# Ordering the picked tokens through HBM, value products one entry later in the prologue, last two heads exchanged

## What was changed

The ranks become row numbers: six indirect DMAs from GpSimd write the gated tokens to a tensor in HBM by rank, and SyncE loads the first 375 rows back as `h1`. `hot`, `pick` and the copy of the result by ScalarE are gone. The first load back and the load of batch 1 stand ahead of the table loads in SyncE's order. In the prologue the value products of an attention entry go behind the next entry's transposes; the first fetched unit of batch 0 moves into the prologue. The heads' order ends 7, 6, and head 7 of the last batch is placed among its last 30 slots. The slots that the planned order aims at are set anew.

```diff
+HEAD_ORDER = (0, 1, 2, 3, 4, 5, 7, 6)
...
-    s += [("G", ("hot", t), 1.2) for t in range(XT)]
-    s += [("T", ("pick", it), 1.31, ("hot", XT - 1)) for it in range(NT)] + [("A", ("h1",), .3)]
+    s += [("G", ("put", t), 1.3) for t in range(XT)]
...
+            end[...] = done + (2 * LANDING if name[0] == "put" else ...)      # LANDING = 2.5
...
-AHEAD = 17
-LATE = {"T": 0, "A": 3, "V": 0}
+AHEAD = 20
+LATE = {"T": 0, "A": 3, "V": 1}
...
+    lanes += [("fetch", 0, FETCH[len(unit_steps(0)):], ...) if kind == "first" else ...]
+    if kind == "last":
+        lanes += [("back", 0, head_steps(HEAD_ORDER[6]), SLOTS - 30, SLOTS - 8)]
...
-BACK_SLOTS = ((39, 66), (75, 98), (95, 107), (121, 131), (134, 165), (173, 191), (11, 40), (19, 29))
-KEEP_SLOTS = ((38, 49), (40, 69))
-FRONT_SLOTS = ((72, 73), (122, 191), (19, 75))
-TOP_SLOTS = ((76, 191), (0, 59))
-FETCH_SLOTS = ((6, 138), (124, 188))
+BACK_SLOTS = ((37, 64), (80, 103), (79, 94), (121, 131), (137, 168), (169, 185), (20, 42), (8, 22))
+KEEP_SLOTS = ((31, 32), (10, 17))
+FRONT_SLOTS = ((55, 56), (108, 177), (8, 64))
+TOP_SLOTS = ((68, 189), (0, 38))
+FETCH_SLOTS = ((8, 138), (131, 191))
...
-    lanes = [..., ("front", 1, deep[PARTS[1]:PARTS[2]])]
+    lanes = [..., ("front", 1, deep[PARTS[1]:PARTS[2]]), ("fetch", 0, unit_steps(0))]
...
+            def load_h1(b):
+                sp.wait_ge(ranked_put, 16 * XT * (b + 1))
+                after(sp, "front", "V", "h2", b=b - 1)
+                sp.dma_start(h1[:, :, :], ranked[0:PICKED, :].rearrange("(t p) f -> p t f", p=TP)).then_inc(h1_loaded, 16)
...
-            for i, h in enumerate(SUMMED):
-                load_table(sp, h, table_loaded[i])
...
+                if kind in ("first", "mid"):
+                    load_h1(b + 2)
+            load_h1(0)
             load_x(1)
+            for i, h in enumerate(SUMMED):
+                load_table(sp, h, table_loaded[i])
+            load_h1(1)
...
-            def hot_(b, t):
...
-                g.tensor_scalar(hot[:, t, :], ranks_row[:, :], rank[:, t:t + 1], None, ALU.is_equal).then_inc(fG, 1)
+            def put(b, t):
+                if t == 0:
+                    pool.wait_ge(*reached("front", "V", "ranks", b=b))
+                    pool.wait_ge(*reached("front", "G", "xg", b=b))
+                    wait(pool, h1_loaded, 16 * b)
+                g.indirect_dma_start(out=ranked[:, :], out_offset=bass.IndirectOffsetOnAxis(ap=rank[:, t:t + 1], axis=0),
+                                     in_=xg[:, t, :], in_offset=None).then_inc(ranked_put, 16)
...
-            def pick(b, it):
...
                     pe.wait_ge(*reached("front", "A", "p", gr, n - 1, b=b))
-                if n >= 2:
+                if n >= 2 and in_prologue(b, gr):
+                    pe.wait_ge(*reached("front", "A", "p", gr, n - 2, b=b))
+                elif n >= 2:
                     pe.wait_ge(*reached("front", "V", "pt_lo", gr, n - 2, b=b))
                     pv(b, gr, n - 2)
...
                     last = tr(pt_bank(b, gr, n)[0:TP, jt * TP:jt * TP + TP], prob[:, n % 2, jt * TP:jt * TP + TP], ident[0:TP, 0:TP])
                 last.then_inc(fT, 1)
+                if in_prologue(b, gr) and n:
+                    pe.wait_ge(*reached("front", "V", "pt_lo", gr, n - 1, b=b))
+                    pv(b, gr, n - 1)
...
-            def h1_(b):
-                act.wait_ge(*reached("front", "T", "pick", NT - 1, b=b))
...
-                    dve.wait_ge(*reached("front", "A", "h1", b=b))
+                    dve.wait_ge(h1_loaded, 16 * (b + 1))
```

More of the change, by code:

```diff
@@ L70, in select_steps @@
             if n < 12:
-                free = [("k", g)] if n < back else [("p", g, n - 1)] * (not deep) + [("pt_lo", g, n - 2)]
-                s += [("T", ("qk", g, n), (.4, .4, .16)[n % NT] + (.65 if n > 1 else 0.), *free)]
+                free = [("k", g)] if n < back else [("p", g, n - 2)] if deep else [("p", g, n - 1), ("pt_lo", g, n - 2)]
+                s += [("T", ("qk", g, n), (.4, .4, .16)[n % NT] + (.65 if n > 1 and not deep else 0.), *free)]
             if n:
-                s += [("T", ("pt", g, n - 1), .33, ("p", g, n - 1), ("pt_lo", g, n - 1 - back))]
+                s += [("T", ("pt", g, n - 1), .33 + (.65 if deep and n > 1 else 0.), ("p", g, n - 1), ("pt_lo", g, n - 2))]
             if n < 12:
@@ L82, in select_steps @@
                 s += [("V", ("pt_lo", g, n - 1), .46, ("ptc", g, n - 1))]
-        s += [("T", ("pv_end", g), 1.3, ("pt_lo", g, 11)), ("V", ("rz", g), .22)]
+        s += [("T", ("pv_end", g), .65 if deep else 1.3, ("pt_lo", g, 11)), ("V", ("rz", g), .22)]
         s += [("V", (what, g, pair), .17 if what == "o1_sum" else .12) for what in ("o1_sum", "o1") for pair in range(2)]
@@ L133, in head_steps @@
     s += [("T", ("knt", h), .35), ("A", ("knt", h), .36)]
-    if h % 2 == 0:
+    if HEAD_ORDER.index(h) % 2 == 0:
         s += [("T", ("q2", h // 2), .63), ("A", ("q2", h // 2), .36)]
@@ L139, in head_steps @@
     s += [("T", ("pv2", h), 1.31), ("V", ("rz2", h), .17), ("V", ("o2", h), .27)]
-    if h % 2:
+    if HEAD_ORDER.index(h) % 2:
         s += [("T", ("o2t", h // 2), .33), ("A", ("o2t", h // 2), .36), ("T", ("wo", h // 2), .65), ("V", ("acc", h // 2), .27)]
@@ L171 @@
 TOP = topk_steps(0) + topk_steps(1)
-BACK = [("G", ("keep_xn2",), .45), ("G", ("keep_h2",), .45)] + [x for h in range(HEADS) for x in head_steps(h)]
+BACK = [("G", ("keep_xn2",), .45), ("G", ("keep_h2",), .45)] + [x for h in HEAD_ORDER for x in head_steps(h)]
 def order(steps, engine):
     return [step[1] for step in steps if step[0] == engine]
-SEQ = {thread: {e: order(steps, e) for e in "TVAG"} for thread, steps in (("front", FRONT), ("top", TOP), ("back", BACK), ("fetch", FETCH))}
+SEQ = {thread: {e: [name for name in order(steps, e) if name[0] != "put"] for e in "TVAG"} for thread, steps in (("front", FRONT), ("top", TOP), ("back", BACK), ("fetch", FETCH))}
 COUNT = {(t, e): {name: i + 1 for i, name in enumerate(SEQ[t][e])} for t in SEQ for e in "TVAG"}
@@ L209, in needs @@
             h = name[1]
-            bank = ("o2", h - 1) if h % 2 else ("acc", (h // 2 - 1) % 4)
+            at = HEAD_ORDER.index(h)
+            bank = ("o2", HEAD_ORDER[at - 1]) if at % 2 else ("acc", (at // 2 - 1) % 4)
             return [("back", bank, -(h == 0)), ("dense", ("kv_copy", SUMMED.index(h)), 0) if h in SUMMED else ("fetch", ("kvg", UNIT.index((h, NT - 1))), 0)]
@@ L233, in lanes_of @@
     lanes = [("combo", n // NC, combo_steps(n), max(8 * n - 14, 0), 8 * n - 4) for n in range(1, NC + (kind != "last"))]
-    lanes += [("fetch", 0, FETCH, 0, FETCH_SLOTS[0][1]) if kind == "first" else ("fetch", 0, FETCH_LATE, *FETCH_SLOTS[0])]
+    lanes += [("fetch", 0, FETCH[len(unit_steps(0)):], 0, FETCH_SLOTS[0][1]) if kind == "first" else ("fetch", 0, FETCH_LATE, *FETCH_SLOTS[0])]
     if kind != "first":
-        lanes += [("back", -1, head_steps(h), *BACK_SLOTS[h]) for h in (6, 7)]
+        lanes += [("back", -1, head_steps(h), *BACK_SLOTS[h]) for h in HEAD_ORDER[6:]]
     lanes += [("back", 0, BACK[:1], *KEEP_SLOTS[0]), ("back", 0, BACK[1:2], *KEEP_SLOTS[1])]
     lanes += [("back", 0, head_steps(h), *BACK_SLOTS[h]) for h in range(6)]
+    if kind == "last":
+        lanes += [("back", 0, head_steps(HEAD_ORDER[6]), SLOTS - 30, SLOTS - 8)]
     lanes += [("top", 0, topk_steps(1), *TOP_SLOTS[1])]
@@ L248, in lanes_of @@
     return lanes
-BACK_SLOTS = ((39, 66), (75, 98), (95, 107), (121, 131), (134, 165), (173, 191), (11, 40), (19, 29))
-KEEP_SLOTS = ((38, 49), (40, 69))
-FRONT_SLOTS = ((72, 73), (122, 191), (19, 75))
-TOP_SLOTS = ((76, 191), (0, 59))
-FETCH_SLOTS = ((6, 138), (124, 188))
+BACK_SLOTS = ((37, 64), (80, 103), (79, 94), (121, 131), (137, 168), (169, 185), (20, 42), (8, 22))
[3 more added lines that the diff above has]
+FETCH_SLOTS = ((8, 138), (131, 191))
 def prologue_order():
     deep = select_steps(deep=True)
-    lanes = [("front", 0, deep), ("top", 0, topk_steps(0)), ("front", 1, front_part(0)), ("front", 1, deep[PARTS[1]:PARTS[2]])]
+    lanes = [("front", 0, deep), ("top", 0, topk_steps(0)), ("front", 1, front_part(0)), ("front", 1, deep[PARTS[1]:PARTS[2]]), ("fetch", 0, unit_steps(0))]
     queue, last_of, end, free, line = {}, {}, {}, dict.fromkeys("TVAG", 0.), []
@@ L282, in prologue_order @@
         free[engine] = start + cost
-        end[thread, engine, name, batch] = start + cost + (LAG[engine] if name[0] != "rows" else LANDING)
+        end[thread, engine, name, batch] = start + cost + {"rows": LANDING, "put": 2 * LANDING}.get(name[0], LAG[engine])
         line.append((thread, engine, name, batch))
@@ L405, in timeline_of @@
             busy[e] += cost
-            end[key[0], e, name, batch] = done + (LAG[e] if name[0] != "rows" else LANDING if name[2] % HALF == HALF - 1 else 0.)
+            end[key[0], e, name, batch] = done + (2 * LANDING if name[0] == "put" else LAG[e] if name[0] != "rows" else LANDING if name[2] % HALF == HALF - 1 else 0.)
```

(59 more changed lines are left out.)

## The computation

```python
scores = jnp.einsum('bnf,fo->bn', inputs, score_proj)
_, top_idx = jax.lax.top_k(scores, 375)
h = take_along_axis(inputs, top_idx) * sigmoid(take_along_axis(scores, top_idx))   # (16, 375, 64)
# attention: 8 heads of 8, bias by relative position, softmax over 375 keys
h = h + attn(layernorm(h))
# memory: per token and head, top 16 of 64 x 2 keys, top 16 of their 256 sums, softmax;
# k, v = weighted sums of 16 rows of 4096 x 64 tables per head; causal attention over 375 tokens; @ Wo
h = h + ffn(layernorm(h))
```

## Baseline

| | us |
|---|---|
| median of 3 runs | 4588.68 (4586.63 to 4596.34) |
| profiled execution, its own time | 4590.06 |
| its span | 4588.3 |
| TensorE busy | 4276.3 (93%) |
| VectorE busy | 3953.6 (86%) |
| ScalarE busy | 3210.7 (70%) |
| GpSimd busy | 2556.9 (56%) |

### Profiler output for the unedited kernel

The page is one execution under the profiler, slowest core; times in us unless marked ns, Lnnn a source line. Parts: engine busy times, 40 slices in busy tenths (PEclk is TensorE's granted clock), DMA queues, the critical chain, the costliest instruction groups (busy, mean ns, idle before and its releaser), DMA issues.

```text
span 4588.3 us, 74088 instructions
## 1 busy us (share of the span) xinstructions
PE 4276.3 (93%) x21782; PEld 2683.4 (58%) x21782; DVE 3953.6 (86%) x15818; ACT 3210.7 (70%) x8049; POOL 2556.9 (56%) x2788
## 2 busy tenths in 40 slices
PE   5589799999999999999999999999999999999998
PEld 3445466656566665656656565665656566565555
DVE  2588699899999999999999899989999999999874
ACT  2256677767677776768777677777768677777765
POOL 2157646565664656556465655646566564755660
PEclk9789899999999999999999999999999999999998
DMA  6001101110110111101011110101111010101110
GB/s 123 2 22 28 33 21 26 26 25 24 24 29 23 25 27 25 26 22 29 22 27 26 25 27 22 28 21 29 24 26 28 22 28 21 28 23 25 29 29 1
DMA packets 148696, 123.15 MB, mean 27 GB/s; under 512 B 114246, under 2 KB 122054, under 8 KB 148294
## 3 DMA queue, kind: packets, MB, share of 16 engines
q0 software_dynamic: 122880, 100.09, 9.2%
q1 hardware_dynamic: 25414, 18.33, 1.9%
HBM read 114.59 MB, written 1.54 MB: 25 GB/s over the span
## 4 chain that ended last, share of the span: by engine, by line
PE 68%; DVE 18%; ACT 5%; POOL 4%; issue 3%; DMA 2%; ACTq 0%; POOLq 0%; DVEq 0%
PE bank L1019 33%; PE bank L1025 9%; PE bank L1077 5%; DVE weight L1626 4%; POOL picked_rows L839 3%; DVE norms L1317 2%; PE bank L953 2%; PE bank L939 2%; PE bank L1094 2%; PE bank L882 2%; ACT weight L1218 2%; ACT picked_rows L1122 1%; PE bank L1078 1%; DMA picked_rows<-in_kv_table_dram,row_index 1%; DVE attn L1387 1%
## 5 line engine op out<-in xcount | busy, mean ns | idle before, releaser
L1019 PE MATMUL bank<-weight,table 128*128 128x375 f32 x6144 | 2498.6, 489 | 110.4 <-DVE weight L1626 101.6
L1218 ACT ACTIVATE weight<-bank,shift 128x375 f32<-128x375 f32 x3072 | 1749.0, 574 | 772.9 <-PE bank L1025 759.2
L839 POOL DMA_INDIRECT picked_rows<-in_kv_table_dram,row_index x1536 | 1882.3, 1225 | 605.9 <-issue 407.8
L1626 DVE SCALAR_TENSOR_TENSOR weight<-bank,weight 128x375 f32<-128x375 f32 x3072 | 1659.3, 543 | 283.8 <-ACT weight L1218 243.3
L1019 PEld LDWEIGHTS bank<-weight,table 128*128 128x128 f32 x6144 | 1073.4, 193 | 517.4 <-DVE weight L1626 311.4
L1025 PE MATMUL bank<-halves,sel 128*128 128x375 f16 x3072 | 1005.7, 327 | 1.2 <-ACT halves L1122 1.2
L1122 ACT ACTIVATE picked_rows<-picked_rows,wkn 125x128 f32<-125x128 f32 x1536 | 525.1, 399 | 56.1 <-DMA picked_rows<-in_kv_table_dram,row_index 52.7
L1025 PEld LDWEIGHTS bank<-halves,sel 128*128 128x128 f16 x3072 | 320.4, 104 | 262.5 <-issue 74.9
L804 POOL TENSOR_TENSOR cand<-top 125x68 f32<-125x68 f32 (+6 forms) x672 | 162.2, 262 | 395.9 <-DVE top L1461 359.3
L816 POOL TENSOR_TENSOR sims<-sims,off 125x384 f32<-125x384 f32 x96 | 82.2, 856 | 530.3 <-DVE off L1512 530.3
L1122 ACT ACTIVATE attn<-bank 125x375 f16<-125x375 f32 (+1 forms) x448 | 217.7, 486 | 162.8 <-PE bank L953 126.5
(11 more groups left out here) (194 smaller groups left out, 6453.6 us busy)
## 6 DMA issues: line engine op xcount, KB each, us to landing
picked_rows<-in_kv_table_dram,row_index POOLq DMA_INDIRECT x1536, 3.4
table<-in_kv_table_dram SPq DMA_DIRECT2D x48, 256.0 KB, 17.9
xin<-in_x_dram SPq DMA_DIRECT2D x16, 187.5 KB
out_dram<-result SPq DMA_DIRECT2D x16, 93.8 KB
hankel<-kvT SPq DMA_DIRECT2D x8, 61.5 KB
w_pk<-in_L_ffn_Wq_pk_dram SPq DMA_DIRECT2D x1, 128.0 KB
w_q<-in_L_ffn_Wq_dram SPq DMA_DIRECT2D x1, 128.0 KB
w_o<-in_L_ffn_Wo_dram SPq DMA_DIRECT2D x1, 128.0 KB
```

The lines of the kernel that those rows point to most:

```text
L839: g.indirect_dma_start(out=picked_rows[:, k, :], out_offset=None, in_=kv_table[:, :], in_offset=bass.IndirectOffsetOnAxis(ap=row_index[:, ...
L1019: mm(kv_bank[:, 0:PICKED], t, weight[:, u % 4, :], start=(tile == 0), stop=(tile == PER_HEAD - 1)).then_inc(pair_sums, 1)
L1218: nc.scalar.activation(weight[:, u % 4, :], score_bank(u)[:, 0:PICKED], ACT.Exp, bias=shift[:, :]).then_inc(pair_exps, 1)
L1626: V.scalar_tensor_tensor(out=weight[:, u % 4, :], in0=score_bank(u)[:, 0:PICKED], scalar=0.0, in1=weight[:, u % 4, :], op0=ALU.is_ge, op1= ...
```

## Forecast, written ahead of the run

The prediction took TensorE to bound the steady part, with VectorE close behind. Its terms, 43 + 6 + 36 + 14 = 99 us, gave 4490 us, range 4450 to 4540.

## Measured

Faster: a run takes 2.4% less time than it did.

The changed kernel takes 4476.31 us, median of 4 runs (4475.85 to 4478.58), against 4589.21 us before: ratio 0.9756, 95% interval 0.9744 to 0.9768. The traced execution spans 4476.8 us, before 4588.3: 111.5 us less.

A forecast was written before the change was run, and what follows sets the result against it.

The forecast's parts named there:

- TensorE is freed of 4.1 us a batch and keeps three quarters of it, 43 us in all: Steady part: the pick's matmuls leave TensorE, 58 us for fourteen batches; three quarters counted, as VectorE is close behind: 43 us.
- The way through HBM is 3 us shorter than comparison and product, twice: Prologue: scatters, landing and load back take 12 to 13 us instead of 15.5 us, 3 us less, twice: 6 us.
- An attention entry in the prologue gets 1 us shorter, 36 us for 36 entries, bounded by the top-k: Prologue: other matmuls cover TensorE's 1.16 us wait for split probabilities; 36 us in all, bounded by the first dense slot's top-k.
- One fetched unit less in the first batch may shorten a wait; nothing counted: First batch: one fetched unit less may shorten the wait near its end; no gain was counted.
- The seventh head goes from the end into the last slots, 14 us: Kernel's end: the seventh head runs among the last slots, so its 15 us go at little cost there: 14 us.
- The way to slower: Each of fourteen batches: VectorE reaches the tokens' sum too early, stalls dense weights over 8 us; 4602 us; slower 0.05.

## Looking back

### Why the prediction was right or wrong

The forecast was 4490 us (4450 to 4540), faster; 4476.31 us was measured. That the sum came so near is in part luck, as misses of both signs met.

The main cause of the measured outcome is not one thing but three parts of similar size, shown by the stages of the two traces: the thirteen middle batches gave 43.5 us, the prologue 34.6, the first batch 24.4; the end gave 9.0 net. Undone one by one in the changed kernel, the slots set anew are worth 85.9 us, the prologue's later value products 39.9, the fetched unit moved into the prologue 32.2 and the way through HBM 18.6. These add up to 176.6 us, more than the 112.9 gained, so the parts lean on one another, and none has a worth of its own.

- *TensorE is freed of 4.1 us a batch and keeps three quarters of it, 43 us in all.* This step failed, though the stage gave 43.5 us. The way through HBM alone, in the kernel before, shortened a middle batch by 1.66 us, 21.5 us in all thirteen. The new slots alone, with the pick by matmul still there, shortened it by 2.49 us, 32.3 us in all. Both together, and the heads exchanged, gave 3.35 us. With the pick put back into the changed kernel a middle batch was only 1.08 us longer. So the way through HBM is a third to a half of it. The rest is the order that was planned anew, with the heads exchanged, and it had no term in the forecast. TensorE's share of 93% was no licence to take its work as the batch's length: against the kernel with the pick put back it has 36 matmuls a batch less, but is busy only 22 us less in the thirteen batches, and idle 8 us more. And three quarters was a guess at VectorE's limit; the wait for VectorE's weights did stay, 85.8 us before and 86.9 after, most of it one stall a batch behind the rank comparisons.
- *The way through HBM is 3 us shorter than comparison and product, twice.* Wrong both times: in batch 0 it takes 17.1 us against 15.6, in batch 1 30.9 against 16.2. In batch 0 two terms were too small: the six scatters took 8.8 us (1.2 each and 0.3 between them) where 7.5 were counted, and from the end of the last to the first use 8.2 us passed where some 5 were left for landing and load; the last scatter alone took 6.4 us to land. In batch 1 the landing was not the cause: GpSimd had other work between the scatters, and 24.5 us passed from the first to the last. In the middle batches the way is covered. What it did to the prologue as a whole isn't settled: alone in the kernel before it made the prologue 4.2 us longer, but the pick put back into the changed kernel made it 5.8 us longer too.
- *An attention entry in the prologue gets 1 us shorter, 36 us for 36 entries, bounded by the top-k.* Right in mechanism, and a little low. The entries went from 3.80 to 2.30 us where both were read, and with the value products put back alone the first dense slot came 42.4 us later. The prologue became only 34.6 us shorter; the fetched unit moved into it costs 3.4 us of the rest.
- *One fetched unit less in the first batch may shorten a wait; nothing counted.* Here a term was missing. With the unit back in the first batch that batch went from 276.8 to 309.3 us, and in every kernel with the unit in the prologue it took 273 to 277 us, in every other one 301 to 309. With the unit back, ScalarE, in order, waits 10 us for gathers ahead of the copy that TensorE needs, and TensorE waits 12.7 us for it; in sum TensorE idles 21.8 us more, and at a granted clock of 0.90 instead of 0.95 the same matmuls are busy 10.7 us longer.
- *The seventh head goes from the end into the last slots, 14 us.* The end became 16.7 us shorter, about as the forecast had it, but the head's place among the slots wasn't cheap, and the 1 us that the forecast left for it was the mis-sized term: the last batch grew from 226.1 to 235.2 us. Over the last two batches and the end the gain is 9.0 us.
- *The way to slower, VectorE stalled by the load back,* didn't come: in the whole trace VectorE waits for the load back once, in the prologue.

What stays open: why other matmuls stay longer on TensorE once the pick is gone, why the pick put back lengthens the prologue, and which of the slots or limits does the work; they were only tried together. The exchange of the heads wasn't tried by itself under either set of slots; its 4.2 us under the old ones is the difference of two kernels that differ in other stages too.

### What to carry to other kernels

Where the engines work through lists fixed ahead, taking work off the busiest engine gives what the new order makes of it: time the old work under the new order and the new work under the old one before you credit either. A wait on one engine's copy may be a third engine's transfers; read the timeline of the engine named, one step further back. A start-up stage with idle engines can be a cheap place for work that crowds the first steady batch: here the fetched unit cost 3.4 us there and saved 32.6 in the batch.

### What the runs showed of the hardware

Waits of TensorE cost more than their length here, as the granted clock fell with them. During a 12.7 us wait it fell to 0.50, and behind the wait the table matmul took 0.96 us instead of 0.48; in that stage, against the one without the wait, TensorE idled 21.8 us more and was busy 10.7 us more for the same 1256 records. In the changed kernel's middle batch that was read closely, a wait of 5.8 us came with 6.8 us at 0.50. A scatter of 125 rows of 256 bytes kept GpSimd for 1.21 us, as long as a comparison over 375 columns (1.22 us), but 0.30 us passed between one scatter and the next, so six in a row took 8.8 us against 7.3; a scatter landed in 2.6 to 6.4 us, 2.8 in the median.
